# Adjacency chunks of four steps instead of two, in half as many slots

### What does this kernel compute?

```python
deg = clip(sum(adj, axis=1) + 1, 1, None)
h_neigh = (adj @ X + X) / deg
z = concat([X, h_neigh], axis=1) @ W + b
out = relu(z)
out = out / maximum(norm(out), 1e-12)
return layernorm(X + out)          # eps 1e-5
```

### What was edited?

A chunk of groups 0 and 1 holds four steps instead of two, so its rows are 8 KB (group 0) and 6 KB (group 1) and its DMA 1 MiB and 768 KB. The ring has 14 slots of twice the width. The last group's chunks stay as they were. VectorE adds one chunk at a time: the first two of a group fold their own halves into `sums`, the others are added whole. The work placed between chunks is renumbered. The wait for `chunk_summed` is capped, because the last group's chunks, which nobody sums, now come round to their own group's slots.

```diff
-STEPS = ((2,) * 32, (2,) * 32, (2, 2) + (4,) * 14 + (2, 2))
+STEPS = ((4,) * 16, (4,) * 16, (2, 2) + (4,) * 14 + (2, 2))
-SLOTS = 28
-SUM_CHUNKS = 2
-SUM_STEPS = SUM_CHUNKS * STEPS[0][0]
+SLOTS = 14
+SUM_STEPS = STEPS[0][0]
...
-ADD_OWN_AT = 5
-TRANSPOSE_OWN_AT, SELF_PART_AT = 5, 6
-TURN_AT = (8, 11, 15, 18, 22, 25, 29, 32)
-PRODUCT_AT = (10, 13, 17, 20, 24, 27, 31, 34)
-START_LAST_AT = 45
-NEIGHBOURS_AT = (None, 3, 1)
-DEGREES_AT = (None, 3, 5)
+ADD_OWN_AT = 2
+TRANSPOSE_OWN_AT, SELF_PART_AT = 2, 3
+TURN_AT = (4, 5, 7, 9, 11, 12, 14, 16)
+PRODUCT_AT = (5, 6, 8, 10, 12, 13, 15, 17)
+START_LAST_AT = 23
+NEIGHBOURS_AT = (None, 2, 1)
+DEGREES_AT = (None, 2, 5)
...
-                    sp.wait_ge(chunk_summed, c.index - SLOTS + 1)
+                    sp.wait_ge(chunk_summed, min(c.index - SLOTS + 1, SUMMED))
...
-            def add_chunks(c):
-                n, part, width = SUM_CHUNKS, sums[c.group], SUM_CHUNKS * c.width
-                for i in range(n):
-                    dve.wait_ge(chunk_landed[c.slot + i], CHUNKS[c.index + i].landing)
-                src = ring[:, c.slot:c.slot + n, 0:c.width]
-                if c.number < 2 * n:
-                    half, to = width // 2, c.number // n
-                    nc.vector.tensor_tensor(part[:, to * half:(to + 1) * half], src[:, 0, :], src[:, 1, :],
-                                            ALU.add).then_inc(chunk_summed, n)
+            def add_chunk(c):
+                part, half = sums[c.group], c.width // 2
+                dve.wait_ge(chunk_landed[c.slot], c.landing)
+                src = ring[:, c.slot, 0:c.width]
+                if c.number < 2:
+                    to = part[:, c.number * half:(c.number + 1) * half]
+                    nc.vector.tensor_tensor(to, src[:, 0:half], src[:, half:c.width], ALU.add).then_inc(chunk_summed, 1)
                 else:
                     dve.wait_ge(chunk_summed, c.index)
-                    to = part[:, :].rearrange("p (i c) -> p i c", i=n)
-                    nc.vector.tensor_tensor(to, to, src, ALU.add).then_inc(chunk_summed, n)
+                    nc.vector.tensor_tensor(part[:, :], part[:, :], src, ALU.add).then_inc(chunk_summed, 1)
...
-            for c in CHUNKS[0:SUMMED:SUM_CHUNKS]:
-                add_chunks(c)
-                if c.number + SUM_CHUNKS == len(STEPS[c.group]):
+            for c in CHUNKS[0:SUMMED]:
+                add_chunk(c)
+                if c.number + 1 == len(STEPS[c.group]):
                     fold_sums(c.group)
-                at = (c.number - ENDING_AT) // SUM_CHUNKS
+                at = c.number - ENDING_AT
```

More of the change, by code:

```diff
@@ L48 @@
 PART = NB // X_PARTS
-SLOTS = 28
-SUM_CHUNKS = 2
-SUM_STEPS = SUM_CHUNKS * STEPS[0][0]
+SLOTS = 14
+SUM_STEPS = STEPS[0][0]
 FOLDS = SUM_STEPS.bit_length() - 1
 HALVES = (slice(0, P // 2), slice(P // 2, P))
-ADD_OWN_AT = 5
-TRANSPOSE_OWN_AT, SELF_PART_AT = 5, 6
-TURN_AT = (8, 11, 15, 18, 22, 25, 29, 32)
-PRODUCT_AT = (10, 13, 17, 20, 24, 27, 31, 34)
-START_LAST_AT = 45
-NEIGHBOURS_AT = (None, 3, 1)
-DEGREES_AT = (None, 3, 5)
+ADD_OWN_AT = 2
[5 more added lines that the diff above has]
+DEGREES_AT = (None, 2, 5)
 ENDING_AT = 4
 assert sum(GROUPS) == OWN and all(sum(s) == NB for s in STEPS) and max(GROUPS) * P <= BANK
-assert GROUPS[LAST] == 1 and SLOTS % SUM_CHUNKS == 0 and PART * D <= BANK and OWN <= PART
+assert GROUPS[LAST] == 1 and PART * D <= BANK and OWN <= PART
 F32 = mybir.dt.float32
@@ L97 @@
 SUMMED = GROUP_END[LAST - 1]
-assert len(CHUNKS) - SLOTS <= SUMMED
 HIDDEN_STEPS = ("DEG", "Z", "EPS_DEG", "M", "Y", "EPS_M", "STATS", "MOMENTS", "INV_STD", "SHIFT")
```

### What did one profiled run look like?

The page is one execution under the profiler, slowest core; times in us unless marked ns, Lnnn a source line. Parts: engine busy times, 40 slices in busy tenths (PEclk is TensorE's granted clock), DMA queues, the critical chain, the costliest instruction groups (busy, mean ns, idle before and its releaser), DMA issues.

```text
span 127.5 us, 2195 instructions; the slowest of 8 cores (122.3 to 127.5 us)
## 1 busy us (share of the span) xinstructions
PE 96.5 (76%) x744; PEld 48.4 (38%) x744; DVE 73.0 (57%) x89; ACT 21.8 (17%) x59; POOL 1.0 (1%) x9
## 2 busy tenths in 40 slices
PE   0059998898695793997967899897785779799900
PEld 0013285345153340543432374662221222398900
DVE  2004367067382680771934596996995779763552
ACT  0220003112011030110310114150021200104240
POOL 3000000000000000000000000000000000000000
PEclk9999999999999999589999999999999999999998
DMA  2899998999999999999999999999999999994110
GB/s 55 198 282 372 393 257 219 332 294 332 352 316 250 269 294 375 372 263 345 300 309 332 317 338 320 334 304 337 352 316 320 307 299 322 274 389 174 39 72 10
DMA packets 13403, 36.12 MB, mean 283 GB/s; under 512 B 1616, under 2 KB 2384, under 8 KB 13392
## 3 DMA queue, kind: packets, MB, share of 16 engines
q1 hardware_dynamic: 13104, 35.69, 88.2%
q10 hardware_dynamic: 288, 0.30, 0.7%
HBM read 35.72 MB, written 0.26 MB: 282 GB/s over the span
## 4 chain that ended last, share of the span: by engine, by line
DMA 41%; SPq 39%; DVE 5%; issue 5%; PE 4%; ACT 3%; ACTq 0%; DVEq 0%
DMA ring<-adj 41%; SPq L222 31%; SPq L216 8%; PE last_ps L466 2%; PE hT_ps L455 2%; DVE sums L332 1%; DVE stats L408 1%; ACT out_sb L303 1%; ACT std L284 1%; DVE y L398 1%; ACT square L295 1%; DVE z L371 1%; PE zn_ps L537 0%; DVE moments L414 0%; ACT hT L272 0%
## 5 line engine op out<-in xcount | busy, mean ns | idle before, releaser
L455 PE MATMUL hT_ps<-ring,x_sb 128*64 128x512 f32 (+1 forms) x256 | 64.0, 589 | 23.5 <-DMA ring<-adj 22.5
L332 DVE TENSOR_TENSOR sums<-sums,ring 128x2048 f32<-128x2048 f32 (+1 forms) x28 | 56.7, 2024 | 34.6 <-DMA ring<-adj 34.1
L455 PEld LDWEIGHTS hT_ps<-ring,x_sb 128*64 128x64 f32 x256 | 16.7, 142 | 54.9 <-issue 52.9
L500 PEld LDWEIGHTS z_self_ps<-w_neigh_pair,x_pairs 128*128 128x128 f32 x64 | 8.1, 199 | 6.3 <-issue 6.3
L484 PEld LDWEIGHTS last_ps<-identity,x_sb 128*128 128x128 f32 x64 | 7.7, 191 | 6.5 <-issue 6.5
L500 PE MATMUL z_self_ps<-w_neigh_pair,x_pairs 128*128 128x128 f32 x64 | 9.8, 298 | 0.0
L466 PE MATMUL last_ps<-xw,ring 128*64 128x65 f32 x256 | 9.7, 224 | 0.1
L326 DVE TENSOR_TENSOR sums<-ring 128x1024 f32<-128x1024 f32 (+1 forms) x4 | 4.3, 1088 | 9.1 <-DMA ring<-adj 9.1
L266 ACT ACTIVATE xw<-z_self_ps 128x512 f32<-128x512 f32 x8 | 4.8, 597 | 27.2 <-PE z_self_ps L500 27.2
L466 PEld LDWEIGHTS last_ps<-xw,ring 128*64 128x64 f32 x256 | 9.0, 137 | 0.9 <-issue 0.2
L484 PE MATMUL last_ps<-identity,x_sb 128*128 128x128 f32 x64 | 9.3, 288 | 0.0
(11 more groups left out here) (42 smaller groups left out, 27.5 us busy)
## 6 DMA issues: line engine op xcount, KB each, us to landing
ring<-adj SPq DMA_DIRECT2D x32, 512.0 KB, 20.4
ring<-adj SPq DMA_DIRECT2D x32, 384.0 KB, 15.7
ring<-adj SPq DMA_DIRECT2D x14, 256.0 KB, 10.2
x_sb<-x SPq DMA_DIRECT2D x8, 256.0 KB, 20.7
ring<-adj SPq DMA_DIRECT2D x4, 128.0 KB, 11.7
out<-out_sb ACTq DMA_DIRECT2D x1, 224.0 KB, 2.0
params_sb<-params ACTq DMA_DIRECT2D x1, 64.0 KB, 4.3
out<-out_sb SPq DMA_DIRECT2D x1, 32.0 KB, 1.5
```

The costliest lines, as they stand in the source:

```text
L332: nc.vector.tensor_tensor(to, to, src, ALU.add).then_inc(chunk_summed, n)
L455: last = nc.tensor.matmul(hT_ps[g][half * D:(half + 1) * D, 0:c.cols], x_sb[:, j, :], ring[:, c.slot, s * c.cols:(s + 1) * c.cols], start= ...
L500: last = nc.tensor.matmul(xw_ps[:, 2 * i:2 * i + 2, :].rearrange("p j d -> p (j d)"), x_pairs[:, i, :], w_neigh_pair[:, :], start=(i == 0) ...
```

### What were the times without the change?

| | before |
|---|---|
| time, median of 3 runs | 131.01 us (130.69 to 131.08) |
| span of the profiled execution, slowest core (2) | 127.5 us |
| spans of the eight cores | 122.3 to 127.5 us |
| TensorE (PE) busy | 96.5 us (76%) |
| VectorE (DVE) busy | 73.0 us (57%) |
| DMA, q1: packets, MB, share of 16 engines | 13104, 35.69, 88.2% |
| chain that ended last | DMA into the ring 41%, SyncE's queue 39% |

### What did the forecast say?

The prediction took the stream of adjacency chunks, at a shared limit, to set the end on the slower core of a pair. Minus 0.5 us for packets plus 0.4 us for coarser landing gave 130.9 us, range 129.6 to 132.3 us.

### Faster or slower?

The kernel now needs 3.2% less time.

The changed kernel took 126.83 us (median of 4 runs, 125.95 to 127.44) beside 130.85 us for the kernel before (4 runs, 130.01 to 131.08): a ratio of 0.968, 95% interval 0.963 to 0.973. That is 4.0 us faster, outside the range that was forecast. For one of the experiments, rows of 4 and 3 KB in DMAs of 1 MiB, no ratio is given, because nine of its ten executions, the traced one among them, lie more than 1.5% above the tenth and count as slow; it is told by its median and by the rates in its trace.

What follows compares the result with a forecast made beforehand.

Steps and rivals of the forecast that it cites:

- longer rows would not help: Adjacency stream, groups 0 and 1: the summed rate is a shared limit, so rows of 8 and 6 KB should gain little.
- the term of minus 0.5 us for fewer and longer packets: Adjacency stream: the gain forecast from fewer and longer packets, minus 0.5 us in the sum.
- the shared limit bounds the stream: Adjacency stream: it sets the end on a pair's slower core, at a shared limit seen as 644 and 658 GB/s.
- the faster core would run further ahead with more bytes under way, and the slower one end later: Pair's streams, twice the bytes in flight: slower core ends 1 to 2 us later, kernel 132.5 us; chance of slower 0.32.
- coarser landing would cost about 0.4 us: Chunk landing: a chunk lands whole, so the first matmul starts some 2 us later; plus 0.4 us in the sum.
- the ending of group 1 would hardly move: After group 1's last chunk: TensorE has two pieces of 0.87 us, but VectorE's add takes 1.76 us already.

### Why was the prediction wrong?

The main cause of the measured 4.0 us is the length of the DMA rows, the contiguous bytes that a DMA brings to one partition. With the new slots and additions kept, but the adjacency brought in the old DMAs of 4 and 3 KB rows, the kernel took 130.61 us, 1.006 times the kernel before. With 8 KB rows in group 0 alone it took 0.985 times (0.979 to 0.992), with 6 KB rows in group 1 alone 0.983 times (0.975 to 0.991), and with both 0.968 times (0.963 to 0.973), so each group's rows bring about half. The number of DMAs, the slots and the additions were the same in the last three.

Two neighbouring cores, a pair, share a rate, and with longer rows a pair moves more: 670 to 684 GB/s between 70 and 92 us, not 656 to 661. Between 20 and 108 us that makes 1.3 MB more per pair, about 2.0 us at 660 GB/s (an estimate), and the mean span of the cores fell by 1.9 us. The slowest span fell by 2.9 us, as the two cores of a pair ended 1.9 us apart and not 4.3 (means over runs). That smaller distance is not due to the rows alone: with the old DMAs in the new ring it was 3.4 us already, though that kernel was no faster. The other 1.1 us of the 4.0 us do not show in the spans of the two traced executions.

**That longer rows would not help: wrong, and the step that failed.** The prediction saw 644 GB/s over cores 1 and 2 in the stretch of 4 KB rows and 658 in that of 3 KB rows, and concluded that the row's length does not act on the shared rate. It compared two stretches that differ in more than the row: in the first, `x` comes in among the chunks, in rows of 2 KB, and TensorE is busy 24.54 of 25 us on core 1. In that stretch, 20 to 45 us, rows of 8 KB gave no higher sum than rows of 4 KB either (639 to 645 GB/s after, 646 to 653 before). Cores 1 and 2 are also not a pair; 0 and 1, 2 and 3 are. In one and the same stretch, 70 to 92 us, and in kernels alike but for group 1's rows, pairs moved 656 to 662 GB/s at 3 KB beside 670 to 684 at 6 KB (rows of group 0 at 8 KB), and 655 to 661 beside 678 to 689 (at 4 KB). Between the old DMAs in the new ring (1.006) and the change (0.968) lie 3.8% of the time, so the term of minus 0.5 us for fewer and longer packets should have been minus 4 to 5 us.

**That the shared limit bounds the stream: right as far as it went.** The DMA engines are busy 0.96 to 1.02 of the time on all cores of both kernels between 20 and 108 us, and in the kernel before core 2 rose to 387 GB/s, with rows of 2 KB, at 112 to 114 us, when core 3's stream had nearly ended (125 GB/s). The Trainium skill's page "HBM Reference", section "Specifications (TRN2)", has two cores share about 716 GB/s, 358 each. The trace agrees that a pair shares, with sums of 630 to 689 GB/s from 20 to 108 us, before and after and with long rows in one group. But a busy engine and a shared limit do not make the rate a constant: it moved by 3 to 4% with the shape of the transfer. The Trainium skill's page "DMA: Bandwidth & Descriptors", section "Specifications", asks 512 B of a transfer for line rate. Here rows of 3 and 6 KB, both far above that, still differ by those 3 to 4%, and the measurement decides.

**That the faster core would run further ahead with more bytes under way, and the slower one end later: wrong in its outcome.** That was the way to slower. The faster core did run ahead at first, at 365 to 378 GB/s between 20 and 30 us (356 to 369 before) beside 276 to 281 on its neighbour, but between 30 and 40 us they had changed places (253 to 278 beside 354 to 365). Over 20 to 45 us all eight cores come to 318 to 326 GB/s, where they had been at 299 to 303 and 345 to 351. On the latest core group 0 was added up at 69.7 us, not 74.7 us. The bytes under way have no part in it: with at most six chunks under way, which halved the landing time of 768 KB, the kernel took 126.20 us, 0.970 times the kernel before.

**That coarser landing would cost about 0.4 us: not contradicted.** The old transfers in the new ring, where a chunk lands as coarsely, took 0.6% longer than the kernel before (0.1 to 1.1%), some 0.8 us. That takes in the slots, the additions and TensorE's stop told below.

**That the ending of group 1 would hardly move: not quite.** The latest of the cores adds up group 1 at 107.1 us, 5.0 us earlier than before, but the latest last matmul starts only 2.8 us earlier (118.4 and 121.2 us). The timeline of TensorE on core 2 of the changed kernel shows where time goes there:

```profile
107.46 0.28 PE L522 MATMUL deg_ps<-ones,sums 128*64 128x1 f32 x5
110.86 0.34 PE L522 MATMUL deg_ps<-ones,sums 128*64 128x1 f32 x6 [3.11 <-issue]
...
111.09 6.93 PE L437 MATMUL last_ps<-xw,ring 128*64 128x65 f32 x175
```

TensorE stands for 3.11 us in the middle of one run of small matmuls, where the program has no wait (1.49 us on core 5, the slowest core); the profile gives no releaser. After the stop its granted clock is at the lower level (1.2 GHz; 0.57 of full speed on average between 111 and 115 us, 0.50 between 112 and 114 us). Then, at the higher level (2.4 GHz), with 3.00 of 3.00 us busy and 11 GB/s of DMA left, TensorE itself ends last on this core.

```profile
111.00:115.00 4.00, 4.00 (x88) 4.00 (x86) 1.66 (x9) 1.40 (x8) 0.00 (x0) 0.57 0.77 270
115.00:118.00 3.00, 3.00 (x102) 2.88 (x98) 1.29 (x10) 1.17 (x5) 0.00 (x0) 1.00 0.04 11
```

The stop fits the loading of TensorE's own code. It comes behind the fifth of these twelve matmuls on six of the eight cores here, and at the same place on 34 of 40 cores in five of the experiments, for 0.2 to 3.1 us. On all these 40 cores TensorE went on 2.2 to 3.1 us after a packet of 16 KB of the queue that the profile calls instruction (q8) had begun. On the eight cores that did not stop it had begun 2.6 to 6.4 us before that matmul, and in the kernel before, where no core stops there, 4.5 us or more. No run moved that place in the program, so this is not shown by experiment, nor was it tried whether the slots that the last chunks now wait for add to the 2.2 us that are lost there.

Why longer rows raise the shared rate stays open; the runs show that they do, that fewer DMAs alone do not (130.37 us with one DMA per chunk and rows of 4 and 3 KB), and that more bytes under way are not needed. Whether long rows do it in as many DMAs as before is not shown. In all kernels the rows of one DMA lie one behind the other in memory, so their length and the distance between their starts changed together, and no run tells these two apart.

### What carries over to other kernels?

Where several cores stream at a shared limit, a DMA share of 1.00 says that the engines are occupied, not that the rate is the best to be had: try longer contiguous rows per partition, and read the GB/s of two cores of a pair together, in the same stretch. Compare rates only where nothing but the row differs. When the slowest core counts, look at how far the cores of a pair part, besides their sum.

### What did the runs show of the hardware that was not expected?

- Pairs moved 3 to 4% more with rows of 6 KB than of 3 KB (678 to 689 against 656 to 662 GB/s). With rows of 8 KB in place of 4 KB the sum between 20 and 45 us did not rise (639 to 645 against 646 to 653); it rose between 40 and 50 us (651 to 660 GB/s with rows of 8 and 3 KB in groups 0 and 1, 622 to 635 with rows of 4 and 6 KB).
- The two cores of a pair shared their rate unevenly for 10 us at a time and by turns: 375 and 276 GB/s on cores 2 and 3 of the changed kernel at 20 to 30 us, 275 and 363 at 30 to 40 us. A window of 25 us hides it (321 and 318).
- DMAs to 64 of 128 partitions, with rows of 8 and 6 KB, kept the engines busy and moved a third less: 444 to 465 GB/s a pair at 70 to 92 us against 670 to 684, and 171.04 us for the kernel. The Trainium skill's page "DMA: Bandwidth & Descriptors", section "Rules for kernel authors", says that two transfers to disjoint halves serialize and that one transfer to all partitions is to be used. The run agrees that they are to be avoided, but not why: as many DMAs to all 128 partitions, with rows of 4 and 3 KB, took 130.61 us.
- About thirteen DMAs were under way at a time, whether of 256, 384 or 512 KB in the kernel before or of 768 KB in the changed one (10.2, 15.7, 20.4 and 29.0 us to landing at some 320 to 340 GB/s; an estimate). It is no fixed number: by the same reckoning it was about eight of 1 MiB (26.7 us at 320 GB/s), and about eight of 768 KB when they came in 256 rows of 3 KB (20.2 us at 328 GB/s).
- TensorE stopped for up to 3.11 us between two matmuls without a wait in the program, at a fixed place in it, and went on 2.2 to 3.1 us after a 16 KB packet of the instruction queue had begun.
